# Moving the clears, the expert weights and the pad rows in SP's program, and the rank products and last scores of layer 1 on TensorE

## The chip, the cores and the metric

One NeuronCore of a Trainium2 chip runs the whole program; the metric is the device time in microseconds (us). PE is TensorE, DVE VectorE, ACT ScalarE, POOL GpSimd and SP SyncE, which here only issues DMAs.

## The reference

Two layers over a batch of 8 sequences of 256 tokens with 128 channels; the context has 64 tokens a sequence. Each layer is a cross-attention with 16 heads of 8 channels and a mixture of experts. Layer 0 has 16 experts with 256 hidden units and two experts a token; layer 1 has 8 experts with 512 hidden units, also two a token.

```python
x = x + _L0_xattn_ref(_layernorm(x), ctx, Wq, Wk, Wv, Wp, bp)      # softmax(q k^T * SCALE) v, then @ Wp + bp
x = x + _L0_ffn_ref(_layernorm(x), Wg, bg, bias, W1, b1, W2, b2)   # top 2 of 16, relu(x W1 + b1) W2 + b2
x = x + _L1_xattn_ref(_layernorm(x), ctx, ctx, pad_mask, subsq_mask, ...)
x = x + _L1_ffn_ref(_layernorm(x), Wg, W1, b1, W2, b2)             # top 2 of 8, gelu, CAPACITY = 256 a choice
```

## The kernel before, in words

Every engine has its own program, written out in order by hand, and the engines meet at semaphores. Nothing is scheduled by a tool: an instruction that waits holds up everything behind it on its engine.

Both attention layers run in rounds, one batch after another, each engine walking through a list of (stage, lead) for round i (`steps`). In a round, batch i gets its transposed scores (`scores_T`, four parts u), the values product (`values`) and the output transposes (`o_transpose`), while batch i+1 gets its scores for the row maxima (`scores`), batch i+2 its queries (`q_product`), batch i-1 is normalised and sent, and batch i-2 gets its place in the experts' input (`ranks`). The queries of a batch are split into three bf16 parts and copied by SP into a stacked tile `qst` with six DMAs (`q_rows`, three of `qh`, two of `qm`, one of `ql`); `scores` of that batch wait until all six have landed. `q_rows` of batch i+2 is issued in round i, so PE reads it at the start of round i+1.

Beside these rows SP issues in the rounds of layer 0: the loads of x, the clears of the experts' input in DRAM (`clear`, 512 KB each; the first two must have landed before POOL scatters batch 0), the small weights of layer 1, and for each pair of experts four weight DMAs (`ffn_weights`) and one DMA of pad rows into layer 1's experts' input (`fill`). All eight pairs must be in before the experts of layer 0 start; the fills only before layer 1's gathers (POOL waits on `filled`).

After layer 0's attention, 62 blocks of 128 token rows go through the experts (`turn`, `hidden`, `result` on PE, `load_block` and `keep_results` on SP, eight blocks ahead). Layer 0's remaining ranks, the table of blocks and layer 1's first normalisations are mixed in by step number.

In layer 1, DVE works in each round (`second_iteration`) on the division of batch i-1, its residual and moments, on the largest logits, the choice and the counts of batch i-2 (`largest`, `chosen`, `one_hot`, `tally`, `running`; PE's `ranks` waits for the last), on four maxima of batch i+1, then `own_ranks`, Newton steps, the normalised rows `xl`, `rank_sums` and `slots`. ACT runs in order `weights` (the exponentials of batch i), `sums` (batch i), `shares` (batch i-2), `xlT`. POOL scatters batch i-2 with four indirect DMAs (`send_second`) once `slots` and ACT's `shares` of it are there. Rounds 6 to 9 are the drain: no new scores, only what batches 4 to 7 still need. When the last scatter has landed, SP loads the experts' windows (`window_in`), and PE keeps itself busy until then with matmuls on a tile of ones (`warm_up`), 36 of them. The eight experts of layer 1 and the last sums follow.

Of the kernel before, what the change touches and what calls it, by code (L numbers as in the profile page):

```python
# [14 lines left out]
B, S, D = 8, 256, 128  # L15
# [178 lines left out]
def mixture_kernel(nc, a, out):  # L194
    with ExitStack() as ctx:
# [6 lines left out]
        sem = Named()  # L202
# [154 lines left out]
        def steps(L, order, first=-3, end=B + 2):  # L357

            for i in range(first, end):
                for stage, lead, *more in order:  # L360
                    if lead is None:
                        stage(L, i)
                    elif 0 <= i + lead < B:
                        stage(L, i + lead, *more)
# [3 lines left out]
        def _(sp):  # L368
            def load_x(g):
                sp.dma_start(m.x[:, 4 * g:4 * g + 4, :], a["x"].rearrange("b s d -> (b s) d")[2 * g * S:2 * (g + 1) * S, :]  # L370
                             .rearrange("(t p) d -> p t d", p=P)).then_inc(in_x[g], 16)
# [15 lines left out]
                                 (m.b2_0[:, EE * D:(EE + 2) * D], a["L0_ffn_b2"][E].rearrange("e d -> (e d)").partition_broadcast(P))):  # L387
                    sp.dma_start(dst, src).then_inc(sem.in_ffn, 16)

            def fill(L, b):  # L390

                if b == 0:
                    sp.wait_ge(sem.in_place, 16 * 4)
                sp.dma_start(xs1[b * REG1 + UP1 - CAP:b * REG1 + UP1, :].rearrange("(p r) d -> p (r d)", r=2),
                             m.padrow[:]).then_inc(sem.filled, 16)

            def empty_rows(i):

                sp.dma_start(ys1[i * 1024:(i + 1) * 1024, :].rearrange("(p r) d -> p (r d)", r=8),
                             m.zero).then_inc(sem.filled, 16)  # L400

            def clear(h, part):

                sp.wait_ge(sem.zero_ok, 1)
                e = 8 * part
                sp.dma_start(xs0[h].rearrange("(e r) d -> r e d", e=E0N)[0:P, e:e + 8, :],
                             m.zero.rearrange("p (e d) -> p e d", e=8)).then_inc(cleared[h], 16)
# [27 lines left out]

            q_rows(0, 1)
            load_x(2)

            def later(L, i):

                if i == 0:
                    load_x(3)
                    k_rows(0, B // 2, B)
                if i == 1:
                    clear(0, 0)
                    clear(0, 1)
                    for dst, src in ((wk[1][:], a["L1_xattn_Wk"]), (wv[1][:], a["L1_xattn_Wv"]), (m.bk[:], a["L1_xattn_bk"])):
                        sp.dma_start(dst, src).then_inc(sem.in_l1, 16)
                if i == 2:
                    for dst, src in ((m.bv[:], a["L1_xattn_bv"].partition_broadcast(P)), (m.bq[:], a["L1_xattn_bq"]),  # L450
                                     (wq[1][:], a["L1_xattn_Wq"])):
                        sp.dma_start(dst, src).then_inc(sem.in_l1, 16)
                if i in (4, 5):
                    clear(1, i - 4)
                if i == 3:
                    for dst, src in ((m.wg1[:], a["L1_ffn_Wg"]), (m.b1_1[:], a["c_b1T"]), (m.b1_0[:], a["c_b1T0"])):
                        sp.dma_start(dst, src).then_inc(sem.in_late, 16)

            def weight_pairs(L, i):

                for b in ((), (), (0, 1), (2,), (3,), (4, 5), (6,), (7,))[i]:
                    ffn_weights(L, b)
                    fill(L, b)

            steps(0, [(q_rows, 2), (later, None), (weight_pairs, None)], first=0, end=B)

# [20 lines left out]
            for J in range(NB0):  # L487
                ahead = min(J + U, NBH - 1) if J < 26 else min(J + U, NBH + 3) if J < NBH else min(J + U, NB0 - 1)
                while loaded <= ahead:
                    load_block(loaded)  # L490
                    loaded += 1
                if J in (2, 6, 10, 14):
                    empty_rows(J // 4)
                if J == 19:
                    k_rows(1, 0, B)
                if J == 54:
                    q_rows(1, 0)
                if J == 60:
                    q_rows(1, 1)
                if J % NBH % 4 == 3 or J % NBH == NBH - 1:  # L500
                    keep_results(J)
# [33 lines left out]
        def _(pe):  # L535
            mm = pe.matmul

            def warm_up(bank, times):

                for _ in range(times):  # L540
                    mm(bank[:, :], m.onesb[:], m.onesb[:].unsqueeze(1).broadcast_to([P, 4, P]))  # L541
# [248 lines left out]
            def order(L):  # L790
                if L == 0:
                    return [(scores_T, 0, 0), (scores, 1, 0), (router, -2), (scores, 1, 1), (xn_transpose, 2), (scores_T, 0, 1), (q_product, 2),
                            (scores, 1, 2), (att_transpose, -1), (scores_T, 0, 2), (ranks, -2), (scores, 1, 3),
                            (project, -1), (scores_T, 0, 3), (first_half, -2), (max_transpose, 1), (values, 0), (warm_rows, None),
                            (o_transpose, 0), (xl_transpose, -1)]
                return [(scores_T, 0, 0), (scores, 1, 0), (xn_transpose, 2), (scores_T, 0, 1), (scores, 1, 1), (q_product, 2),
                        (scores, 1, 2), (scores_T, 0, 2), (warm_rows, None), (scores_T, 0, 3), (scores, 1, 3), (ranks, -2),
                        (max_transpose, 1), (values, 0), (xl_transpose, -1), (o_transpose, 0), (router, -1)]

            for b in range(2):  # L800
# [82 lines left out]
            for u in range(4):  # L883
                scores(1, 0, u)
            max_transpose(1, 0)
            steps(1, order(1), first=0)
            last_counts()
            warm_up(PA[0], 36)


            def expert_x(e):
# [38 lines left out]
        def _(dve):  # L930
# [93 lines left out]
            def on(b):  # L1024
                return 0 <= b < B
# [169 lines left out]
            def rank_sums(L, b):  # L1195
                n = B * L + b
                dve.wait_ge(sem.own_ok, n + 1)
                at["ranks"] = mark(dve.tensor_reduce(m.rk[:, 2 * b:2 * b + 2, :], m.rt[:, n % 2, :, :, 0:EN[L]], AX.X, ALU.add))
# [129 lines left out]
            def second_iteration(L, i):  # L1328

                done_, add, scored, query, fresh, then_fresh = i - 2, i - 1, i + 1, i + 2, i + 3, i + 4  # L1330
                if on(add):
                    inverse_sums(1, add)
                    divide(1, add)
                if on(done_):
                    largest(1, done_)
                if on(add):
                    residual(1, add)
                if on(done_):
                    chosen(1, done_)
                    one_hot(1, done_)  # L1340
                if on(scored):
                    maximum(1, scored, 0)
                if on(add):
                    add_moments(1, add)
                if on(done_):
                    tally(1, done_)
                if on(add):
                    add_mean(1, add)
                if on(query):
                    bias_query(query)  # L1350
                if on(done_):
                    running(1, done_)
                if on(scored):
                    maximum(1, scored, 1)
                if on(query):
                    rest_query(1, query)
                if on(scored):
                    maximum(1, scored, 2)
                if on(query):
                    low_query(1, query)  # L1360
                if on(scored):
                    maximum(1, scored, 3)
                if on(done_):
                    own_ranks(1, done_)
                if i <= B:
                    newton(1, i)
                late = then_fresh < LATE
                if on(then_fresh) and not late:
                    add_scaled(then_fresh, 0)
                if on(add):  # L1370
                    rows_out(1, add)
                if on(done_):
                    rank_sums(1, done_)
                if on(then_fresh) and not late:
                    add_scaled(then_fresh, 1)
                if on(done_):
                    slots(1, done_)
                if on(add) and add >= PAIRED:
                    second_rows(add)
                if on(fresh) and late:  # L1380
                    shifts(1, fresh)
                if late:
                    add_rows(then_fresh, 0)
                    add_rows(then_fresh, 1)
                if on(then_fresh):
                    fresh_moments(1, then_fresh)
                if on(fresh) and not late:
                    shifts(1, fresh)
                if on(then_fresh):
                    fresh_mean(1, then_fresh)  # L1390
# [688 lines left out]
```

## Time and profile before

| | |
|---|---|
| three runs, median | 338.3 us (338.09 to 339.64) |
| the profiled execution, its own time | 337.33 us |
| its span, first to last instruction | 335.5 us |
| busy PE / DVE / ACT / POOL | 78% / 69% / 54% / 44% of the span |
| mean granted TensorE clock | 0.944 of full speed |

The span is the profile's measure from the first to the last instruction; the time holds 1.8 us more around it. Shares of busy time are averages over stages that are bound by different things, so they say little about what one stage waits for.

### The profile page before, as it was taken

Reading aid. Unit: us, or ns where it says so; the run is one execution under the profiler, and the core shown is the slowest. Engines: PE = TensorE matmul, PEld = TensorE weight load, DVE = VectorE, ACT = ScalarE, POOL = GpSimd, SP = SyncE. Lnnn points to the kernel's source line nnn. Section 1 sums busy time; section 2 is a strip of 40 time slices with the busy share of each in tenths; the row PEclk is TensorE's granted clock in tenths of the full one; section 3 lists DMA queues with packets and bytes.
Section 4 is the critical chain, followed back from the end, with each engine's and each line's share of the span. In section 5 each row is a group of like instructions: output and inputs, shape, how many; then the busy total and the mean of one; then the engine's idle time right before and its main releaser. Section 6 shows DMA issues by size and latency. Waiting matters only on the chain.

```text
span 335.5 us, 7726 instructions
## 1 busy us (share of the span) xinstructions
PE 263.2 (78%) x2153; PEld 198.1 (59%) x2169; DVE 231.8 (69%) x945; ACT 181.2 (54%) x515; POOL 146.5 (44%) x176
## 2 busy tenths in 40 slices
PE   6567899699778989798999777888888468999500
PEld 2435566455558788687989555565655234899500
DVE  7878798678876677577777759999887721234324
ACT  2476767465456746556788465777655220745100
POOL 7260005523463712426870067555555772154600
PEclk9879999989999999999999999999999959999955
DMA  8332466757984555926555326544454114111157
GB/s 197 84 73 78 126 181 187 215 149 199 274 255 140 172 174 152 189 67 157 156 145 142 105 70 212 135 130 140 139 154 144 52 53 110 52 39 42 32 156 235
DMA packets 66906, 46.24 MB, mean 138 GB/s; under 512 B 8624, under 2 KB 62256, under 8 KB 66864
## 3 DMA queue, kind: packets, MB, share of 16 engines
q1 hardware_dynamic: 62048, 37.37, 40.3%
q0 software_dynamic: 3680, 7.71, 8.0%
q10 hardware_dynamic: 1136, 0.66, 0.9%
q8 instruction: 19, 0.31, 0.4%
q14 instruction: 23, 0.19, 0.2%
HBM read 22.01 MB, written 15.84 MB: 113 GB/s over the span
## 4 chain that ended last, share of the span: by engine, by line
PE 42%; DVE 23%; DMA 10%; issue 10%; SPq 4%; ACT 4%; POOL 3%; DVEq 1%; ACTq 1%; POOLq 0%
PE ps L836 7%; PE ps L827 6%; DVE mx L1032 6%; PE ps L904 4%; PE ps L913 4%; DMA qst<-ql 4%; SPq L434 3%; DMA w<-ys 2%; PE ps L618 2%; PE ps L690 2%; PE ps L698 2%; PE ps L817 2%; PE ps L637 2%; PE ps L675 1%; DMA xb<-xs 1%
## 5 line engine op out<-in xcount | busy, mean ns | idle before, releaser
L1901 POOL DMA_INDIRECT xs<-xl,slot x32 | 31.6, 987 | 43.6 <-DVE slot L1203 35.7
L1937 POOL DMA_INDIRECT hT<-ys,yrow x32 | 34.9, 1091 | 34.2 <-issue 27.0
L1032 DVE TENSOR_REDUCE mx<-ps 128x8 bf16<-128x512 f32 x64 | 43.1, 684 | 9.3 <-PE ps L637 9.0
L1829 ACT ACTIVATE oT<-ps,b 128x128 f32<-128x128 f32 x124 | 38.8, 365 | 15.5 <-PE ps L827 13.2
L1738 ACT ACTIVATE pT<-ps 128x512 f32<-128x512 f32 x64 | 37.7, 592 | 15.0 <-PE ps L676 14.1
L836 PE MATMUL ps<-w,oT 128*128 x248 | 40.9, 287 | 1.4 <-ACT oT L1829 0.6
L827 PE MATMUL ps<-xbT,w1b 128*128 128x128 f32 x248 | 38.4, 277 | 1.0 <-DVE yb L1533 0.7
L1926 POOL DMA_INDIRECT xs<-xl,slot x32 | 32.0, 1002 | 13.4 <-issue 7.9
L836 PEld LDWEIGHTS ps<-w,oT 128*128 128x128 f32 x248 | 32.5, 191 | 6.2 <-issue 5.7
L827 PEld LDWEIGHTS ps<-xbT,w1b 128*128 128x128 f32 x248 | 32.8, 192 | 2.4 <-ACT xbT L1673 1.6
L1673 ACT ACTIVATE xbT<-ps 128x128 f32<-128x128 f32 (+1 forms) x70 | 20.1, 288 | 22.8 <-PE ps L817 11.3
L676 PE MATMUL ps<-qst,kst 128*128 128x256 bf16 x128 | 32.0, 277 | 0.0
L637 PE MATMUL ps<-kst,qst 128*128 128x128 bf16 x256 | 24.5, 220 | 7.7 <-DMA qst<-ql 4.4
L1533 DVE TENSOR_TENSOR yb<-ps,b 128x128 f32<-128x128 f32 x62 | 17.9, 288 | 18.1 <-PE ps L836 17.6
L2021 POOL DMA_INDIRECT ys<-yb,xb x16 | 15.6, 977 | 24.9 <-DVE yb L1652 22.2
L637 PEld LDWEIGHTS ps<-kst,qst 128*128 128x128 bf16 x256 | 18.7, 100 | 12.1 <-issue 4.8
L1525 DVE COPY w1b<-w 128x256 f32 x62 | 19.0, 307 | 5.4 <-PE ps L827 3.0
L1882 ACT ACTIVATE hT<-ps,b 128x256 f32<-128x256 f32 x32 | 14.2, 474 | 11.7 <-PE ps L904 11.7
L690 PE MATMUL ps<-pT,vb 128*32 128x256 f32 x256 | 17.2, 384 | 1.5 <-ACT pT L1738 1.4
L817 PE MATMUL ps<-ident,xb 128*128 128x128 f32 x62 | 17.1, 278 | 1.4 <-DMA xb<-xs 1.4
L541 PE MATMUL ps<-onesb 128*128 128x512 bf16 x54 | 17.1, 487 | 1.1 <-DVE onesb L940 1.1
L1992 POOL TENSOR_TENSOR x<-x,bp 128x256 f32<-128x256 f32 x8 | 6.4, 796 | 24.7 <-DMA xs<-hT 24.5
(241 smaller groups left out, 616.7 us busy)
## 6 DMA issues: line engine op xcount, KB each, us to landing
w<-in_L_ffn_W SPq DMA_DIRECT2D x24, 256.0 KB
xb<-xs SPq DMA_DIRECT2D x62, 64.0 KB, 2.9
ys<-yb SPq DMA_DIRECT2D x14, 256.0 KB, 2.8
qst<-qh SPq DMA_DIRECT2D x45, 64.0 KB, 2.6
xs<-hT SPq DMA_DIRECT2D x4, 512.0 KB, 4.4
w<-in_L_ffn_W SPq DMA_DIRECT2D x16, 128.0 KB
ys<-hT SPq DMA_DIRECT2D x4, 512.0 KB, 3.6
w<-ys SPq DMA_DIRECT2D x8, 256.0 KB, 7.1
```

Source lines behind the costliest of these rows:

```text
L637: i = mm(o[:, c * P:(c + 1) * P], m.qst[:, n % 3, 4 * g + c, t * P:(t + 1) * P], m.kst[:, b, 4 * g + c, :, :], start=(L == 0), stop=True, ...
L676: i = mm(o, m.kst[:, b, 2 * u + c, :, :], m.qst[:, n % 3, 2 * u + c, :], start=False, stop=True, skip_group_check=True)
L690: i = mm(PO[r:r + 32, (c // 4) * S:(c // 4 + 1) * S], vb[L][:, b, c, :], m.pT[:, c, :])
L817: pe.transpose(PA[J % 2][:, 0:P], m.xb[:, J % U, 0:D], m.ident[:]).then_inc(sem.bx_ps, 1)
L827: i = mm(to_bank(J)[:, g * P:(g + 1) * P], m.w1b[:, J % 4, g * P:(g + 1) * P], m.xbT[:, J % 2, 0:P])
L836: i = mm(to_bank(J)[:, F0:F0 + D], m.h0[:, J % 2, g * P:(g + 1) * P], m.w2_0[:, g, bass.ds(e * D, D)], start=(g == 0), stop=(g == 1))
L1032: dve.tensor_reduce(m.mx[:, n % 2, u // 2, 8 * (u % 2):8 * (u % 2) + 8], PA[u % 2][:].rearrange("p (h k) -> p h k", h=8), AX.X, ALU.max).t ...
L1738: fn(m.pT[:, 2 * u:2 * u + 2, :].rearrange("p c q -> p (c q)"), PT_[u % 2][:], ACT.Exp, scale=SCALE).then_inc(sem.pT_ok, 1)
L1829: i = fn(m.h0[:, J % 2, g * P:(g + 1) * P], [PT_[0], PT_[1], PO][J % 3][:, g * P:(g + 1) * P], ACT.Relu, bias=m.b1_0[:, bass.ds(e, 1), g])
L1901: pool.indirect_dma_start(xs0[b // SPLIT], bass.IndirectOffsetOnAxis(ap=m.slot[:, 2 * b + t, k:k + 1], axis=0), m.xl[:, b % XLB, 0, t, 0:D ...
L1926: pool.indirect_dma_start(xs1, bass.IndirectOffsetOnAxis(ap=m.slot[:, 2 * b + t, k:k + 1], axis=0), xl[:, k, t, :], None, bounds_check=E1N ...
L1937: pool.indirect_dma_start(m.yl[:, b % 4, k, t, :], None, ys0[b // SPLIT], bass.IndirectOffsetOnAxis(ap=m.yrow[:, 2 * b + t, k:k + 1], axis=0),
```

## The change

It has five parts. (a) The first two clears are issued ahead of the rounds, behind the load of x's third part. (b) Layer 0's rounds 1 and 2 take one pair of experts' weights each, where round 2 took two. (c) The eight fills leave the rounds and are issued at blocks 16 to 23 of the experts. (d) In layer 1, PE's `ranks` stands between `scores_T` 2 and `scores_T` 3, and DVE's `own_ranks`, `rank_sums` and `slots` move ahead of the last maximum and ahead of the Newton steps. (e) In the drain, PE issues the first two `scores_T` of the last batch ahead of `xl_transpose`, `o_transpose` and `router`, DVE takes residual and moments of the batch that is divided ahead of the largest logits of the other, and the last warm-up has 26 matmuls.

```diff
@@ SP
             load_x(2)
+            clear(0, 0)
+            clear(0, 1)
...
                 if i == 1:
-                    clear(0, 0)
-                    clear(0, 1)
...
-                for b in ((), (), (0, 1), (2,), (3,), (4, 5), (6,), (7,))[i]:
+                for b in ((), (0,), (1,), (2,), (3,), (4, 5), (6,), (7,))[i]:
                     ffn_weights(L, b)
-                    fill(L, b)
...
+                if J == 16:
+                    sp.wait_ge(sem.in_place, 16 * 4)
+                if 16 <= J < 16 + E1N:
+                    fill(J - 16)
@@ PE
-                        (scores, 1, 2), (scores_T, 0, 2), (warm_rows, None), (scores_T, 0, 3), (scores, 1, 3), (ranks, -2),
+                        (scores, 1, 2), (scores_T, 0, 2), (ranks, -2), (warm_rows, None), (scores_T, 0, 3), (scores, 1, 3),
...
-            steps(1, order(1), first=0)
+            steps(1, order(1), first=0, end=B - 2)
+            steps(1, order(1)[:-3], first=B - 2, end=B - 1)
+            scores_T(1, B - 1, 0)
+            scores_T(1, B - 1, 1)
+            xl_transpose(1, B - 3)
+            o_transpose(1, B - 2)
+            router(1, B - 3)
+            steps(1, order(1)[4:5] + order(1)[7:], first=B - 1, end=B)
+            steps(1, order(1), first=B)
             last_counts()
-            warm_up(PA[0], 36)
+            warm_up(PA[0], 26)
@@ DVE, second_iteration
                     divide(1, add)
+                if on(add) and not on(scored):
+                    residual(1, add)
+                    add_moments(1, add)
                 if on(done_):
                     largest(1, done_)
...
+                if on(done_):
+                    own_ranks(1, done_)
                 if on(scored):
                     maximum(1, scored, 3)
                 if on(done_):
-                    own_ranks(1, done_)
+                    rank_sums(1, done_)
+                if on(done_):
+                    slots(1, done_)
                 if i <= B:
                     newton(1, i)
```

SP's program in layer 0's rounds 2 and 3: the end of the rows of batch 4, layer 1's small weights, the pairs of weights (w_0 and b_0) with their pad rows, and the first rows of batch 5. Before:

```order
L434 DMA qst<-ql 16x8x256
L452 DMA bv<-in_L_xattn_bv 128x128
L452 DMA bq<-in_L_xattn_bq 128x1
L452 DMA wq<-in_L_xattn_Wq 128x128
L388 DMA w_0<-in_L_ffn_W 128x2x256
L388 DMA w_0<-in_L_ffn_W 128x2x128 x2
L388 DMA b_0<-in_L_ffn_b 128x256
L394 DMA xs<-padrow 128x276
L388 DMA w_0<-in_L_ffn_W 128x2x256
L388 DMA w_0<-in_L_ffn_W 128x2x128 x2
L388 DMA b_0<-in_L_ffn_b 128x256
L394 DMA xs<-padrow 128x276
```

The same stretch of SP's program after the change, up to the rows of batch 5:

```order
L432 DMA qst<-ql 16x8x256
L450 DMA bv<-in_L_xattn_bv 128x128
L450 DMA bq<-in_L_xattn_bq 128x1
L450 DMA wq<-in_L_xattn_Wq 128x128
L388 DMA w_0<-in_L_ffn_W 128x2x256
L388 DMA w_0<-in_L_ffn_W 128x2x128 x2
L388 DMA b_0<-in_L_ffn_b 128x256
L432 DMA qst<-qh 16x8x256 x3
```

Between the two sets of rows stood ten DMAs for experts and pads, and four stand there now.

PE's program in the drain, from the values product of batch 6 (L690) on: xl (L724) is the transpose of batch 5's rows, oT (L698) the output transposes of batch 6, wg (L734) the router of batch 5; then come the transposed scores of batch 7, two rows L675 and L676 for each half of a part, of which the first half of part 0 is shown. Before:

```order
L690 MATMUL ps<-pT,vb 32x256 x8
L724 MATMUL ps<-ident,xl 128x128 x2
L698 MATMUL ps<-ident,oT 128x128 x4
L734 MATMUL ps<-wg,xlT 128x8 x2
L675 MATMUL ps<-mb,sel 128x256
L676 MATMUL ps<-qst,kst 128x256
```

The same stretch after the change; it ends at the ranks of batch 5 (L766 with oh), and part 3 of the scores comes right behind them:

```order
L691 MATMUL ps<-pT,vb 32x256 x8
L676 MATMUL ps<-mb,sel 128x256
L677 MATMUL ps<-qst,kst 128x256
...
L725 MATMUL ps<-ident,xl 128x128 x2
L699 MATMUL ps<-ident,oT 128x128 x4
L735 MATMUL ps<-wg,xlT 128x8 x2
L676 MATMUL ps<-mb,sel 128x256
L677 MATMUL ps<-qst,kst 128x256
L676 MATMUL ps<-mb,sel 128x256
L677 MATMUL ps<-qst,kst 128x256
L766 MATMUL ps<-oh,upper 128x8
```

Eight score products now stand ahead of the three small steps, and the ranks of batch 5 stand ahead of part 3 of the scores, where they stood behind all four parts.

DVE's program in round 7, from the reciprocals of batch 6 to the counts of batch 5 (the second L1166, which `ranks` waits for). Before:

```order
L1096 RECIPROCAL rec<-ps 128x32
L1103 TENSOR_TENSOR att<-ps,rec 128x256
L1120 MAX v<-ps 128x8 x2
L1215 TENSOR_TENSOR x<-x,att 128x256
L1132 MAX_INDEX i<-v,ps 128x8 x2
L1139 TENSOR_TENSOR oh<-iota_e,i 128x4x8
L1045 BN_STATS st<-x 128x6 x2
L1155 TENSOR_TENSOR s<-s,oh 128x2x8
L1050 BN_AGGR mv<-st 128x2 x2
L1166 TENSOR_TENSOR s<-s,oh 128x2x8
```

The same stretch of DVE's program after the change:

```order
L1105 RECIPROCAL rec<-ps 128x32
L1112 TENSOR_TENSOR att<-ps,rec 128x256
L1224 TENSOR_TENSOR x<-x,att 128x256
L1054 BN_STATS st<-x 128x6 x2
L1129 MAX v<-ps 128x8 x2
L1059 BN_AGGR mv<-st 128x2 x2
L1141 MAX_INDEX i<-v,ps 128x8 x2
L1148 TENSOR_TENSOR oh<-iota_e,i 128x4x8
L1164 TENSOR_TENSOR s<-s,oh 128x2x8
L1175 TENSOR_TENSOR s<-s,oh 128x2x8
```

The residual and the moments of batch 6 moved from between the steps of batch 5 to ahead of them; the number of instructions is the same.

## Rows read from the trace of the kernel before

**Rows 1.** page's DMA issues, query rows: count, size, median us to landing

```profile
qst<-qh SPq DMA_DIRECT2D x45, 64.0 KB, 2.6
```

**Rows 2.** timeline of SP, layer 0's rounds: start, us, queue, line, operation

```profile
29.16 1.83 SPq L434 DMA_DIRECT2D qst<-qh  x3
...
41.31 1.22 SPq L406 DMA_DIRECT2D xs<-hT  x2
...
46.26 2.36 SPq L434 DMA_DIRECT2D qst<-qh  x3
...
56.74 0.49 SPq L394 DMA_DIRECT2D xs<-padrow  x1
57.73 1.84 SPq L434 DMA_DIRECT2D qst<-qh  x3
...
60.90 0.61 SPq L434 DMA_DIRECT2D qst<-ql  x1
```

**Rows 3.** timeline of ACT, high part of batch 5's queries

```profile
55.74 0.38 ACT L1673 ACTIVATE qh<-ps 128x256 bf16<-128x256 f32 x1
```

**Rows 4.** timeline of PE, first scores of batch 5, wait ahead

```profile
64.70 0.38 PE L637 MATMUL ps<-kst,qst 128*128 128x128 bf16 x4 [2.17 <-DMA qst<-ql]
```

**Rows 5.** timeline of POOL, first scatter of batch 5, last of all

```profile
263.52 0.99 POOL L1926 DMA_INDIRECT xs<-xl,slot  x1 [1.06 <-issue]
...
277.94 0.97 POOL L1926 DMA_INDIRECT xs<-xl,slot  x1 [0.30 <-issue]
```

**Rows 6.** stretches: length, busy per engine, granted clock, DMA share, GB/s

```profile
66.00:68.00 2.00, 2.00 (x11) 1.40 (x10) 1.75 (x10) 1.29 (x3) 0.00 (x0) 0.50 0.81 252
68.00:70.00 2.00, 2.00 (x23) 1.67 (x22) 1.77 (x5) 1.34 (x4) 0.00 (x0) 0.67 0.24 72
```

**Rows 7.** timeline of POOL, its first wait for the clears

```profile
47.38 0.73 POOL L1992 TENSOR_TENSOR x<-x,bp 128x256 f32<-128x256 f32 x1 [24.53 <-DMA xs<-hT]
```

**Rows 8.** timeline of SP, loads of blocks 28 to 30

```profile
137.44 1.64 SPq L476 DMA_DIRECT2D xb<-xs  x3
```

**Rows 9.** timeline of PE, block 28's transpose, and a wait for DVE

```profile
141.82 0.27 PE L817 MATMUL ps<-ident,xb 128*128 128x128 f32 x1
...
144.46 0.37 PE L592 MATMUL ps<-keep,onesb 64*128 64x512 bf16 x1 [0.22 <-DVE live L997]
```

**Rows 10.** timeline of PE, layer 1's round 2, the wait for xl

```profile
220.00 0.41 PE L724 MATMUL ps<-ident,xl 128*128 128x128 f32 x2 [0.29 <-DVE xl L1241]
```

**Rows 11.** timeline of PE, rounds 6 and 7, warm-up, first expert

```profile
256.28 0.66 PE L698 MATMUL ps<-ident,oT 128*128 128x128 f32 x4 [0.30 <-ACT oT L1673]
...
259.00 0.28 PE L675 MATMUL ps<-mb,sel 128*128 128x256 bf16 x1
...
259.68 0.17 PE L765 MATMUL ps<-oh,upper 128*128 128x8 bf16 x1
...
260.72 1.07 PE L690 MATMUL ps<-pT,vb 128*32 128x256 f32 x16 [0.70 <-ACT pT L1738]
...
272.47 10.41 PE L541 MATMUL ps<-onesb 128*128 128x512 bf16 x36
283.37 0.41 PE L896 MATMUL ps<-ident,xb 128*128 128x128 f32 x2 [0.49 <-DMA xb<-xs]
```

**Rows 12.** timeline of DVE, round 7, from reciprocals to counts

```profile
256.97 0.36 DVE L1096 RECIPROCAL rec<-ps 128x32 f32<-128x32 f32 x1 [1.08 <-PE ps L698]
...
259.40 0.13 DVE L1166 TENSOR_TENSOR s<-s,oh 128x16 bf16<-128x16 bf16 x1
```

**Rows 13.** timeline of ACT, last weights, shares of batch 5

```profile
260.09 0.58 ACT L1738 ACTIVATE pT<-ps 128x512 f32<-128x512 f32 x1
...
262.35 0.22 ACT L1768 ACTIVATE xl<-ee 128x32 f32<-128x32 f32 x1
```

**Rows 14.** stretches ahead of the experts of layer 1

```profile
267.00:276.00 9.00, 5.62 (x24) 2.88 (x25) 3.68 (x21) 2.00 (x4) 7.13 (x10) 0.52 0.18 58
278.00:281.00 3.00, 3.00 (x16) 1.35 (x15) 0.00 (x0) 0.00 (x0) 0.91 (x1) 1.00 0.16 47
```

More of the change, by code:

```diff
@@ L388, in ffn_weights, with fill @@
                     sp.dma_start(dst, src).then_inc(sem.in_ffn, 16)
-            def fill(L, b):
-                if b == 0:
-                    sp.wait_ge(sem.in_place, 16 * 4)
+            def fill(b):
                 sp.dma_start(xs1[b * REG1 + UP1 - CAP:b * REG1 + UP1, :].rearrange("(p r) d -> p (r d)", r=2),
@@ L1333, in second_iteration @@
                     divide(1, add)
+                if on(add) and not on(scored):
+                    residual(1, add)
+                    add_moments(1, add)
                 if on(done_):
                     largest(1, done_)
-                if on(add):
+                if on(add) and on(scored):
                     residual(1, add)
+                if on(add) and not on(scored):
+                    add_mean(1, add)
                 if on(done_):
@@ L1342, in second_iteration @@
                     maximum(1, scored, 0)
-                if on(add):
+                if on(add) and on(scored):
                     add_moments(1, add)
@@ L1346, in second_iteration @@
                     tally(1, done_)
-                if on(add):
+                if on(add) and on(scored):
                     add_mean(1, add)
@@ L1371, in second_iteration @@
                     rows_out(1, add)
-                if on(done_):
-                    rank_sums(1, done_)
                 if on(then_fresh) and not late:
                     add_scaled(then_fresh, 1)
-                if on(done_):
-                    slots(1, done_)
                 if on(add) and add >= PAIRED:
```

## Prediction

> **What bounds the kernel now.** I read the timeline of each engine first, because the shares of busy time (PE 78%, DVE 69%) mix stages with different limits. In layer 0's rounds a loop sets the pace: PE makes the queries of a batch, ACT copies their high part, SP issues six row DMAs, and PE may not start that batch's next scores before the sixth has landed. The reader is to see the loop in its worst turn: ACT has the high part of batch 5 ready at 55.74 + 0.38 = 56.12 [rows 3], SP is still issuing weights and pad rows until 56.74 + 0.49 = 57.23 and starts the rows at 57.73, the last of them at 60.90 [rows 2], and PE, ready at 64.70 - 2.17 = 62.53, starts at 64.70 [rows 4]. From issue to landing such a row takes 2.6 us in the median [rows 1]; here it took up to 64.70 - 60.90 = 3.8 with PE's start in it.
>
> The second place is the drain of layer 1. POOL's scatters run nearly back to back from the first of batch 5 at 263.52 to the last at 277.94 + 0.97 [rows 5]: twelve of them, 11 steps in 14.42 us, 1.31 each. The experts' windows are loaded behind the last one, and PE starts the experts at 283.37 and is the busiest engine until the end. So a delay of the first scatter of batch 5 goes to the end of the kernel one for one, and a gain only if POOL's inputs come earlier too.
>
> **The change part by part.** *(b) and (c), in layer 0's rounds.* Six DMAs leave SP's stretch ahead of batch 5's rows: four of a pair and two pad rows. A pad row's issue took 0.49 and a row's 0.61 [rows 2], so six are about 3 us and at the least 6 x 0.49 = 2.9. SP would be free at 57.23 - 2.9 = 54.3, before the high part is ready at 56.12. The rows of batch 4 started at 46.26, right behind what they waited for; with the same step the rows of batch 5 start at about 56.2, 1.53 earlier, and the last at 59.37. With the landing of before (3.8) PE starts at 63.17, a gain of 1.53. With 2.6 and 0.25 for PE's start it is 62.2, before PE is ready at 62.53, a gain of the whole wait of 2.17. The weights of two pairs were being moved in that stretch and those of one will be, so I lean to the short landing: **-1.9**.
>
> The Trainium skill ("DMA: Bandwidth & Descriptors", section "Anatomy of one DMA") gives a DMA about 2.0 us of fixed cost and its bytes at 436 GB/s; an estimate from that page for 64 KB is 2.15 us, shorter than the 2.6 of the row. By the page the rows are there before PE is, and the sum would have -2.17 in place of -1.9; the row is what was measured, and the sum goes by it.
>
> Behind that wait PE ran at a granted clock of 0.50 from 66 to 68 and 0.67 from 68 to 70, and was busy in all of both stretches [rows 6]. Half speed over about 2 x 1 + 2 x 0.66 = 3.3 us makes PE lose at most 1.65 us. How much of it DVE's and ACT's own work would have taken anyway isn't seen; both were busy 1.3 to 1.8 of each 2 us. If the wait goes, the clock should stay; bounds 0 and -1.65, I take **-0.4**, since these rounds are bound by a loop over several engines rather than by PE alone.
>
> *Round 1.* The pair 0 takes the place of the clears ahead of batch 4's rows: four DMAs, about 2.0, for 1.22 [rows 2]. SP is 0.8 later, of which 0.5 was free ahead of 46.26; the rows go 0.3 later, and PE did not wait for them, so nothing.
>
> *(a) The clears ahead.* They go into SP's free time before batch 2's rows at 29.16 [rows 2], issued at about 25 to 26.2. Before, the first clear was issued at 41.31 and POOL was released by them at 47.38, 6.1 later [rows 2, 7]; now that is about 31, and nobody waits. The danger is the six row DMAs of batch 2 issued meanwhile. Behind the clears of before, three row issues took 2.36 instead of 1.84 [rows 2]. If the rows are issued 0.5 later and land up to 0.7 later, PE is 0 to 1.2 late: **+0.3**.
>
> *(c) The fills at blocks 16 to 23.* SP has a backlog there: the loads of blocks 28 to 30 were issued at 137.44 [rows 8], and block 28 was transposed at 141.82 [rows 9]. Four fills ahead of it, 0.49 each, bring its load to 139.4, and with about 3 us of landing to 142.4. PE waited for DVE at 144.46 anyway, but only 0.22 [rows 9]. So 0 to +1.2 in all, and mostly covered: **+0.2**. POOL needs the fills only before layer 1's gathers.
>
> *(d) Layer 1's rounds.* DVE's rank sums and slots now run ahead of the Newton steps and xl: two small instructions, 0.35 to 0.4. PE waited 0.29 for xl in round 2 [rows 10]; in most rounds it did not. 0 to +0.8, **+0.3**.
>
> *(e) The drain.* In round 7, PE's output transposes of batch 6 stood at 256.28 behind a wait of 0.30 [rows 11]; eight score products at 0.11 come ahead of them, 0.88 - 0.30 = 0.58 late. DVE's division, which started at 256.97 on them, and the counts of batch 5 behind it, which ended at 259.40 + 0.13 [rows 12], go with them: 260.1, or 260.6 if the new order, with residual and moments first, leaves gaps. Before, PE's ranks stood behind all four parts of the scores, at 259.68, and part 3 was at 259.00 [rows 11]. Now part 3 stands behind the ranks, eight products and the counts' arrival: 260.5 to 260.9. ACT's last weights started at 260.09 [rows 13], about 0.5 behind the start that part 3's second half allows; now they start at 261.1 to 261.5, so 1.0 to 1.4 later. The values product, at 260.72 after them [rows 11], ACT's sums behind it and the shares of batch 5 at 262.35 [rows 13] are in line behind, and so is POOL's first scatter of batch 5. I take **+1.2**. Bounds: +1.8 if DVE also loses the two gaps, and -0.9 if the earlier slots close POOL's pause of 1.06 ahead of that scatter [rows 5]; the pause ended with the shares, though, not the slots.
>
> *The shorter warm-up.* The gap from PE's last counts to the first expert was 283.37 - 272.47 = 10.9, of which 36 products took 10.41 and 0.49 was idle [rows 11]. At full clock 16 products touch a stretch of 3 us, two of them only its edges [rows 14], so one is 0.21, and ten fewer take 2.1 us less if the slow ones stay. PE would stand idle 2.2 to 2.6 us right before the experts, as POOL and the load aren't earlier. The wait of 2.17 before 64.70 was followed by about 3.3 us at half clock [rows 4, 6]. With the same here, in experts that PE bounds, up to 1.65 is lost; the experts' first us also wait for loads, so 0 to +1.7, and I take **+1.2**.
>
> The Trainium skill ("TensorE: Matmul & The Clock Gate", section "What's actually happening") says that the throttled state is the default and that activity releases it. By that rule ten idle products are not free even though nobody reads them; by counting instructions alone the term would be 0 and the forecast 1.2 lower. The trace agrees so far as rows 6 show.
>
> Sum: -1.9 - 0.4 + 0.3 + 0.2 + 0.3 + 1.2 + 1.2 = **+0.9**. The profiled execution took 337.33 (span 335.5 and 1.8 around it), so 338.2; the median of the runs stands 0.97 above it, so 339.2. About 0.5%, 1.7 us, can be told from no change.
>
> **The rivals.** *A, faster.* The drain isn't late (ACT's weights are ready in another order, or POOL's pause closes) or the clock doesn't drop, and layer 0 gives more than 1.9. For it: two waits of before are named and removed. Against it: part 3 stands behind DVE's counts in the program itself. Without both drain terms the sum is -1.5, and -2.4 with POOL's pause closed: 336.8 to 335.9 on the scale of the runs. *B, slower by the clock.* One mechanism: the idle 2.2 to 2.6 us before the experts costs a longer stretch at half clock. Before, PE had 0.52 on average from 267 to 276, 9 us long, after short bursts of work with waits between [rows 14]. If the first 7 us of the experts run like that, PE loses up to 3.5 in place of 1.2, and the sum is +3.2: 341.5. It decides when the stretch is over 4 us long. *C, the change doesn't do what it says.* The rows of batch 5 land as late as before, because the transfers and not the issues hold them, or what the loop gains is waited off at another engine in rounds 4 to 7: the sum loses 2.3 and is +3.2: 341.5 also. *D, same by a full clock.* All as forecast, but the clock does not drop: +0.9 - 1.2 = -0.3: 338.0.
>
> **How the numbers follow.** Chances: the forecast (from 338.3 up to 340.5, both drain terms near their value) 0.37, D 0.17, A 0.23, B 0.12, C 0.11. The predicted time is the forecast's, 339.2. Its own range is 338.0 to 340.8. The range reaches down to A's second sum less 0.4 for the clock of layer 0, 335.5, and up to 341.8, B and C with 0.3 more. Faster by over 0.5% is below 336.6: most of A and part of D with a larger gain in layer 0, 0.27. Slower is above 340.0: B, C and the upper part of the forecast, 0.33. The rest is 0.40.
>
> **What would show it.** In the profile after: the rows of batch 5 issued at about the end of ACT's high part, and no wait of 2 us before that batch's scores, with the clock at 1.00 behind it; rows of batch 2 still three in 1.84; no wait for loads at blocks 28 to 31; the first scatter of batch 5 1.2 us later, measured from the start of round 6, and POOL's scatters back to back to the end; the PE idle before the first expert 2.2 to 2.6, and a clock below 1.00 behind it for about 3 us. I am wrong if part 3 does not wait for the ranks, if the first scatter of batch 5 comes no later, or if the gap from the last counts to the first expert is below 8.5 us.

## The result: 1.8% slower, outside the range

| | median of runs | span of the profiled execution | granted clock |
|---|---|---|---|
| before | 338.96 us (338.09 to 339.64) | 335.5 us | 0.944 |
| changed | 344.86 us (343.65 to 346.08) | 344.2 us | 0.922 |

Each kernel has four runs here. The ratio is 1.0176, with a 95% interval of 1.0124 to 1.0227. The forecast was 339.2, the range up to 341.8. A second set of five rounds gave 1.0194 (1.0138 to 1.0251). The times of one kernel spread over 2 to 3% in these sets, before's from 334.95 to 346.61. So each ratio below is taken against runs of before on the same chip, and stretches inside the profiles, most of which repeat better, show where the time went. The a runs and b1 are of one chip, and so are the c, the d and the f runs; between these four sets a difference of two ratios is less sure.

The stretches are measured between starts: v0 to v7 are the values products of rounds 0 to 7, s5 and s15 the first scatter of batch 5 and the last of all. The fourth column holds layer 0's experts. All in us.

| profile | layer 0: v0-v3 | v3-v4 | v7 to layer 1's v0 | layer 1: v4-v5 | v6-v7 | v7-s5 | s5-s15 | first expert to PE's last |
|---|---|---|---|---|---|---|---|---|
| before | 27.36 | 12.75 | 100.74 | 8.97 | 6.22 | 2.80 | 14.42 | 31.69 |
| changed | 27.30 | 10.57 | 101.94 | 12.11 | 7.41 | 3.48 | 15.47 | 34.13 |
| a1_again | 28.62 | 10.61 | 103.03 | 9.93 | 7.41 | 3.66 | 15.52 | 32.91 |
| a2_clears_back | 31.45 | 9.29 | 103.42 | 9.63 | 7.40 | 3.67 | 15.51 | 33.77 |
| a3_warm36 | 28.14 | 9.88 | 103.22 | 9.84 | 7.41 | 3.65 | 15.34 | 31.68 |
| b1_setup_only | 27.89 | 9.59 | 104.42 | 9.07 | 6.22 | 2.80 | 14.37 | 31.69 |
| c1_layer1_rounds | 27.30 | 13.18 | 101.30 | 9.30 | 6.66 | 2.80 | 14.54 | 31.68 |
| c3_ranks_last | 27.31 | 10.56 | 102.20 | 9.04 | 6.19 | 3.65 | 15.39 | 33.97 |
| c4_fills_back | 28.09 | 10.57 | 100.32 | 9.32 | 7.41 | 3.09 | 15.47 | 33.14 |
| d1_filler | 27.30 | 10.57 | 103.73 | 9.86 | 7.41 | 2.80 | 15.08 | 31.69 |
| d2_one_pair_a_round | 29.07 | 9.95 | 100.84 | 9.04 | 6.22 | 2.80 | 14.39 | 31.68 |
| d3_fills_early | 27.84 | 9.59 | 100.09 | 9.59 | 7.41 | 2.85 | 15.46 | 33.36 |
| d4_three_undone | 27.97 | 9.58 | 100.23 | 9.12 | 6.19 | 2.80 | 16.09 | 31.68 |
| f2_and_pe_order | 28.01 | 10.59 | 100.38 | 9.04 | 6.34 | 2.80 | 14.41 | 31.68 |

The profiles of c2_drain_only and f1_setup_two_parts are of executions slower than the rest of their kernel and are left out of the table; in both the stretch from v7 to layer 1's v0 is long (103.70 and 103.99) with the pad rows in the rounds, but PE loses that time at half clock in the first 24 us of it and waits for no rows at block 28.

**What was won** stands where it was expected. The stretches that answer to [rows 6] in the changed kernel:

```profile
66.00:68.00 2.00, 1.96 (x20) 1.60 (x18) 1.63 (x9) 1.10 (x3) 1.69 (x3) 1.00 0.72 171
68.00:70.00 2.00, 1.64 (x25) 1.34 (x22) 1.97 (x6) 1.11 (x4) 0.38 (x1) 1.00 0.57 183
```

The clock is 1.00 in both, where it was 0.50 and 0.67. PE's wait for batch 5's rows, against [rows 4]:

```profile
65.84 0.38 PE L638 MATMUL ps<-kst,qst 128*128 128x128 bf16 x4 [0.79 <-DMA qst<-ql]
```

0.79 is left of 2.17, and v3-v4 is 2.2 us shorter, of which the wait makes 1.4.

**The first loss** is in layer 0's experts. SP's timeline of the changed kernel at the place of [rows 8]:

```profile
130.49 0.45 SPq L392 DMA_DIRECT2D xs<-padrow  x1
131.12 0.33 SPq L473 DMA_DIRECT2D xb<-xs  x1
131.50 0.46 SPq L392 DMA_DIRECT2D xs<-padrow  x1
132.14 0.33 SPq L473 DMA_DIRECT2D xb<-xs  x1
132.52 0.46 SPq L392 DMA_DIRECT2D xs<-padrow  x1
133.16 0.33 SPq L473 DMA_DIRECT2D xb<-xs  x1
133.53 1.39 SPq L392 DMA_DIRECT2D xs<-padrow  x1
135.02 1.87 SPq L412 DMA_DIRECT2D krep<-kh  x3
...
138.88 0.59 SPq L480 DMA_DIRECT2D ys<-yb  x1
139.66 0.41 SPq L473 DMA_DIRECT2D xb<-xs  x1
```

Each fill stands between two loads, four of them ahead of layer 1's key rows (krep) too, and the one at 133.53 took 1.39. Block 28's load starts at 139.66 in place of 137.44, and two more fills stand among the loads of 28 to 30. A fill moves 138 KB, more than twice the 64 KB of a load (the DMA issues from 130 to 148 us):

```profile
xs<-padrow SPq DMA_DIRECT2D x8, 138.0 KB, 3.7
```

On PE, against [rows 9]:

```profile
144.28 0.30 PE L818 MATMUL ps<-ident,xb 128*128 128x128 f32 x1 [2.10 <-DMA xb<-xs]
```

PE starts on block 28's rows 4.6 after their load was issued. The chain that ended last (start, us, what) shows a second transfer that is late there, the kept results, whose buffer DVE waits to write again:

```profile
138.23 0.60 SPq L412
138.83 0.04 issue
138.88 5.11 DMA ys<-yb
144.03 0.40 issue
```

```profile
144.54 0.29 DVE L1547 TENSOR_TENSOR yb<-ps,b 128x128 f32<-128x128 f32 x1 [2.98 <-DMA ys<-yb]
```

Before, the same transfer was issued at 136.66 and landed 4.7 later, ahead of DVE's need. So it is its late issue that made DVE wait, more than its 5.11.

**The second loss** begins in round 7 of layer 1. PE in the changed kernel (the ranks, then the values product, the router, the warm-up and the first expert), against [rows 11]:

```profile
265.00 0.17 PE L766 MATMUL ps<-oh,upper 128*128 128x8 bf16 x1 [2.08 <-DVE s L1175]
...
266.49 1.78 PE L691 MATMUL ps<-pT,vb 128*32 128x256 f32 x16 [0.69 <-ACT pT L1752]
...
280.35 7.45 PE L542 MATMUL ps<-onesb 128*128 128x512 bf16 x26
290.86 0.66 PE L905 MATMUL ps<-ident,xb 128*128 128x128 f32 x2 [3.06 <-DMA xb<-xs]
291.99 3.78 PE L913 MATMUL ps<-xbT,w 128*128 128x256 f32 x8 [0.47 <-ACT xbT L1687]
```

The wait for the counts is 2.08, and the values product behind it takes 1.78 where it took 1.07. The stretches around it, with the columns of [rows 6]:

```profile
261.00:263.00 2.00, 1.88 (x16) 1.34 (x13) 1.11 (x3) 1.42 (x5) 0.99 (x1) 1.00 0.00 0
263.00:265.00 2.00, 0.00 (x0) 0.03 (x1) 1.72 (x14) 1.05 (x3) 1.57 (x3) 1.00 0.21 71
265.00:267.00 2.00, 1.31 (x20) 0.87 (x24) 1.44 (x8) 0.60 (x1) 1.63 (x2) 0.93 0.12 39
267.00:269.00 2.00, 1.92 (x15) 0.55 (x7) 0.60 (x3) 0.69 (x3) 0.24 (x1) 0.50 0.13 35
```

PE did nothing from 263 to 265, and from 267 the granted clock is 0.50, the 1.2 GHz level. POOL, against [rows 5]:

```profile
269.97 0.99 POOL L1940 DMA_INDIRECT xs<-xl,slot  x1 [2.58 <-issue]
...
275.45 0.24 POOL L1924 COPY xl<-ids 128x4 int32<-128x4 int32 x1 [0.23 <-DVE xl L1250]
276.35 0.99 POOL L1940 DMA_INDIRECT xs<-xl,slot  x1 [0.65 <-POOL xl L1924]
```

POOL paused 2.58 ahead of batch 5 (1.06 before), and 0.65 ahead of batch 6 where it had gone on at once, because it now waits for DVE's xl.

**The third loss** is behind the warm-up: 3.06 us of idle PE, then

```profile
291.00:293.00 2.00, 1.53 (x4) 0.95 (x5) 1.47 (x9) 0.38 (x1) 0.00 (x0) 0.50 0.94 258
293.00:295.00 2.00, 2.00 (x6) 1.64 (x5) 0.00 (x0) 0.99 (x3) 0.00 (x0) 0.50 0.52 145
```

### The profile page after: what moved, and what is told of

The parts are those of the page before. It is cut to its first block, busy times and chain, and to the rows that moved or that the text cites. A ratio compares the mean times of both kernels' runs of the same rounds, so it can differ in the third digit from the quotient of the medians.

```text
span 344.2 us, 7706 instructions
## 1 busy us (share of the span) xinstructions
PE 267.3 (78%) x2143; PEld 200.8 (58%) x2159; DVE 234.1 (68%) x945; ACT 181.8 (53%) x515; POOL 145.7 (42%) x176
## 4 chain that ended last, share of the span: by engine, by line
PE 45%; DVE 20%; DMA 11%; issue 9%; SPq 7%; ACT 4%; POOL 2%; ACTq 1%; DVEq 1%; POOLq 0%
PE ps L837 7%; PE ps L828 5%; PE ps L913 5%; DVE mx L1041 5%; SPq L432 4%; PE ps L922 4%; DMA qst<-ql 3%; PE ps L638 3%; DMA ys<-yb 2%; PE ps L619 2%; PE ps L676 2%; PE ps L677 2%; DMA w<-ys 2%; PE ps L691 2%; PE ps L818 2%
## 5 line engine op out<-in xcount | busy, mean ns | idle before, releaser
L638 PE MATMUL ps<-kst,qst 128*128 128x128 bf16 x256 | 25.7, 228 | 5.7 <-DMA qst<-ql 4.0
L638 PEld LDWEIGHTS ps<-kst,qst 128*128 128x128 bf16 x256 | 20.0, 104 | 10.6 <-issue 3.7
L691 PE MATMUL ps<-pT,vb 128*32 128x256 f32 x256 | 17.9, 397 | 1.4 <-ACT pT L1752 1.4
L913 PE MATMUL ps<-xbT,w 128*128 128x256 f32 x64 | 17.5, 422 | 0.9 <-ACT xbT L1687 0.9
L1663 DVE TENSOR_TENSOR yb<-ps,b 128x256 f32<-128x256 f32 x8 | 3.4, 425 | 20.5 <-PE ps L922 20.5
```

The costliest lines, as they stand in the source:

```text
L638: i = mm(o[:, c * P:(c + 1) * P], m.qst[:, n % 3, 4 * g + c, t * P:(t + 1) * P], m.kst[:, b, 4 * g + c, :, :], start=(L == 0), stop=True, ...
L691: i = mm(PO[r:r + 32, (c // 4) * S:(c // 4 + 1) * S], vb[L][:, b, c, :], m.pT[:, c, :])
L913: mm(m.ps[g][:, 0:S], m.w1_1[:, e, g * P:(g + 1) * P], m.xbT[:, e % 2, :]).then_inc(sem.eh_ps, 1)
```

## Experiments

Ratios are to the kernel before; five rounds each. Those of the changed kernel are 1.0176 and 1.0194.

**a1_again**, the changed kernel unchanged.

> The changed kernel once more, to separate what belongs to the program from what one execution happened to do. Theory 1 (program): 5 to 6 us slower than before again, with the waits of the first profile in their places: 2.1 us for block 28's rows at 144.28, half clock in the drain and in the first experts, and row DMAs of batch 7 that take 3.2 us for three. Theory 2 (chance): the half-speed stretch in round 0 (28 to 31 us, 2.6 us in all at the first values product) and the slow row issues of batch 7 (3.24 us, and 3.1 us of delay behind them) are of that execution alone; the time spreads over 2 us and a second profile shows at least one of the two gone, with a span nearer 340.

Measured 1.0194 (1.0138 to 1.0251). Both theories hold in part. The waits for block 28 (1.63 here) and for the counts are there again, as are both half-clock stretches. What went is the 3.24 us for three row issues in round 4 (2.70 here, 1.84 in a3) and most of v4-v5's 12.11; and v0, at 33.87 in the first profile, was 31.91. So 4.1 us of the first profile's 8.7 us of longer span did not repeat, though v0-v3 and layer 0's experts took 2.4 more here; this span is 342.4, 6.9 longer than before's.

**a2_clears_back**

```diff
-            clear(0, 0)
-            clear(0, 1)
             def later(L, i):
...
                 if i == 1:
+                    clear(0, 0)
+                    clear(0, 1)
```

> The changed kernel with the two clears back in round 1 of layer 0. If the clears ahead of the rounds cost the 2.6 us seen at the first values product, this is about 2.5 us faster than the changed kernel. If that delay is the clock of the start (1.0 of it was there before the clears were issued), it is within 1 us of the changed kernel.

1.0200 (1.0139 to 1.0260), the same. But v0-v3 is 31.45: clears and pair 0 now share round 1, the rows of batch 4 are late, and PE waits:

```profile
55.84 0.58 PE L638 MATMUL ps<-kst,qst 128*128 128x128 bf16 x4 [1.23 <-DMA qst<-ql]
```

The granted clock is 0.50 from 56 to 62 behind it. The wait that (b) takes out of round 4 comes back in round 3 unless (a) empties round 1. The clears ahead are what makes (b) work, and they cost no more than the time can show.

**a3_warm36**: `warm_up(PA[0], 36)` in place of 26.

> The changed kernel with the last warm-up back at 36 products. If PE's 3.06 us of idle time ahead of the experts bring the half clock behind it, the first experts run at full clock here and the kernel is 1.5 to 3.5 us faster than the changed one. If the half clock comes from the thin work of the drain before it, products or not, it is the same within 0.7 us. The part changed first by my forecast was worth 1.2 us.

1.0105 (1.0064 to 1.0146), 0.9% better; the first theory. The first expert comes after 1.18 us of idle time, the clock is 1.00 there, and the experts take 31.68 us again in place of 32.9 to 34.1 in the profiles with 26 products.

```profile
290.50 0.41 PE L905 MATMUL ps<-ident,xb 128*128 128x128 f32 x2 [1.18 <-DMA xb<-xs]
291.38 1.99 PE L913 MATMUL ps<-xbT,w 128*128 128x256 f32 x8 [0.47 <-ACT xbT L1687]
```

**b1_setup_only**: the kernel before with (a), (b) and (c).

> The kernel before with the SP parts alone: clears ahead, one pair of weights a round, fills at blocks 16 to 23; layer 1 and the drain as before. By the forecast of these parts (-2.3 + 0.3 + 0.2) it is 1.8 us faster than before, about 337. By the first profile after (2.2 us won at batch 5's rows, 1.9 lost at block 28) it is within 0.7 us of before, or 2 us slower if the clears cost round 0 what they seemed to.

0.9986 (0.9938 to 1.0034). v3-v4 gave 3.2 us, and the experts took 3.7 back. That is the second reading; the interval by itself does not exclude the first, 1.8 us faster (0.9947).

**c1_layer1_rounds**: the kernel before with (d) alone.

> The kernel before with part (d) alone: ranks between scores_T 2 and 3 on PE, own_ranks, rank_sums and slots earlier on DVE, in all rounds of layer 1. By the forecast of (d) it is 0.3 us slower. Theory 1 (the ranks' place makes the drain late): part 3 of round 7 waits for the counts, about 0.5 to 1 us more from the values product of round 6 to that of round 7, and about 1 us more in round 5 for the rows of batch 6: 1.5 to 2.5 us slower. Theory 2 (the drain's own edits do it): no more than 0.5 us slower.

1.0101 (1.0055 to 1.0146), 1.9 to 5.0 us. The profile shows 0.33 in v4-v5 and 0.44 in v6-v7, part 3 waiting 0.55 for the counts, and the clock stays at 1.00 in round 7. The mechanism is that of the first theory, but the stretches that (d) touches give only 0.9 us (with 0.15 in v5-v6). Where the rest comes from is not shown.

**c2_drain_only**: the kernel before with (e) alone, 36 products.

> The kernel before with part (e) alone, the warm-up at 36: first scores of batch 7 ahead of the output transposes of batch 6, residual and moments first on DVE; the ranks stay behind part 3. Theory 1: part 3 no longer waits for the counts, so the values product of round 7 comes no later than before (6.2 us behind that of round 6) and the total is the same within 1 us, if not 0.5 faster. Theory 2: the later output transposes and the later counts cost by themselves, and this is 1.5 us or more slower.

1.0013 (0.9984 to 1.0043), the first theory: with the ranks behind part 3 the drain's own edits do no harm that the time shows (at most 0.43%, 1.5 us).

**c3_ranks_last**

```diff
-                        (scores, 1, 2), (scores_T, 0, 2), (ranks, -2), (warm_rows, None), (scores_T, 0, 3), (scores, 1, 3),
+                        (scores, 1, 2), (scores_T, 0, 2), (warm_rows, None), (scores_T, 0, 3), (scores, 1, 3), (ranks, -2),
```

> The changed kernel with one edit undone, the place of the ranks on PE. Theory 1 (the ranks ahead of part 3 hold PE about 2 us in round 7, and the clock falls behind that wait): the values product of round 7 is 6.2 to 6.5 us behind that of round 6 in place of 7.41, at full clock (1.07 us in place of 1.93), POOL's scatters follow each other without pauses, and the kernel is 2 to 3 us faster than the changed one. Theory 2 (clock and pauses come from elsewhere): it wins 1.2 us at most.

1.0082 (1.0050 to 1.0114), 0.9 to 1.1% better. v6-v7 is 6.19 and v4-v5 9.04, so both of those losses are the ranks' place. But the half clock and POOL's 3.65 stayed: the ranks, now ahead of the values product, wait 1.59, and PE is nearly empty before them all the same.

```profile
261.00:263.00 2.00, 0.41 (x13) 0.30 (x11) 1.46 (x13) 1.25 (x4) 1.70 (x3) 1.00 0.21 71
263.00:265.00 2.00, 1.97 (x20) 0.69 (x18) 1.74 (x10) 0.03 (x1) 1.47 (x3) 0.51 0.12 39
```

**c4_fills_back**: each `fill` back behind its pair of weights.

> The changed kernel with the fills back in the rounds of layer 0, each behind its pair of weights. Theory 1 (the fills at blocks 16 to 23 delay SP's loads): the wait of 1.6 to 2.1 us for block 28's rows goes, layer 0's experts take about 100.8 us from values product to values product, as before, in place of 101.9 to 103.4, and the kernel is 1.2 to 2.5 us faster than the changed one. Theory 2 (that stretch varies by itself): the wait stays or the stretch stays near 103. The rounds of layer 0 should lose nothing by 0.49 us more of SP's time in each.

1.0146 (1.0102 to 1.0189). The interval overlaps with the changed kernel's, so the profile decides: no wait for block 28's rows, and 100.32 us for the experts.

**d1_filler**: 36 products at the end, and

```diff
-            steps(1, order(1)[4:5] + order(1)[7:], first=B - 1, end=B)
+            scores_T(1, B - 1, 2)
+            warm_up(PA[0], 8)
+            steps(1, order(1)[8:], first=B - 1, end=B)
```

> The changed kernel with the last warm-up at 36, and with eight products on the tile of ones put into PE's wait of 2.08 us for the counts in round 7. It is compared with the version that has the 36 alone. Theory 1 (the half clock in the drain follows from that empty stretch): the values product of round 7 takes 1.07 us in place of 1.93, the first scatter of batch 5 starts 2.8 us behind it in place of 3.65, the twelve scatters take 14.5 in place of 15.4, so 1.7 to 1.9 us less; the wait itself stays, 7.4 us between the two values products. Theory 2 (the clock falls for another reason, or POOL's pauses have another source): nothing of it changes.

1.0053 (1.0010 to 1.0096) against 1.0105 for a3; the intervals overlap, so the time does not show a gain. In the profile the wait is filled, and the values product is at full speed:

```profile
263.43 1.89 PE L542 MATMUL ps<-onesb 128*128 128x512 bf16 x8
265.67 0.17 PE L766 MATMUL ps<-oh,upper 128*128 128x8 bf16 x1 [0.35 <-DVE s L1177]
267.16 1.07 PE L691 MATMUL ps<-pT,vb 128*32 128x256 f32 x16 [0.69 <-ACT pT L1754]
```

The granted clock stays at 1.00 for 13 us behind v6, where in the six profiles with an empty wait of 2.08 it fell 6.7 to 8.3 us behind v6. v7-s5 is 2.80 as before, v6-v7 still 7.41. What the fall costs depends on when it comes: v7-s5 is 3.48 to 3.67 in four of the six, 3.09 in c4 and 2.85 in d3, where it came last. s5-s15 fell only to 15.08, so 0.66 of it is not the clock.

**d2_one_pair_a_round**: the kernel before with (b), pad rows with their pairs.

> The kernel before with one edit: layer 0's rounds 1 and 2 take one pair of weights each, each with its pad rows as before. Theory 1 (the one useful part of the change): from the values product of round 3 to that of round 4 it takes 9.6 to 10.6 us in place of 12.75, nothing later is worse, and the kernel is 1.5 to 2.5 us faster than before. Theory 2 (the time won there is given back at the next rounds or in the experts): within 0.7 us of before.

1.0021 (0.9975 to 1.0067), the second theory: 2.8 us won in v3-v4, 1.7 lost in v0-v3, by a wait of 1.63 for batch 4's rows, as in a2.

**d3_fills_early**

```diff
-                if J == 16:
+                if J == 5:
                     sp.wait_ge(sem.in_place, 16 * 4)
-                if 16 <= J < 16 + E1N:
-                    fill(J - 16)
+                if 5 <= J < 5 + E1N:
+                    fill(J - 5)
```

> The changed kernel with the fills at blocks 5 to 12 in place of 16 to 23. Theory 1 (SP's backlog between blocks 16 and 27 is what they cost): at 5 to 12 SP has the time, the wait for block 28's rows goes, layer 0's experts take about 100.8 us, and it is 1.5 to 2.2 us faster than the changed kernel. Theory 2 (the transfers cost, wherever they are): the stretch stays at 102 to 103, with the wait at another block.

1.0059 (1.0016 to 1.0102). The same eight transfers, and 100.09 us: the place costs, not the transfers by themselves. What at blocks 16 to 23 does the harm, SP's late issues or 1.1 MB more of traffic beside the key rows, is not separated.

**d4_three_undone**: the edits of c4, c3 and a3 together.

> The changed kernel with three things undone at once: fills back in the rounds, ranks back behind part 3, the last warm-up back at 36. What is left of the change is the clears ahead, one pair a round, and the orders of the drain and of DVE. Theory 1 (these three are the loss): 1 us slower to 2 us faster than before, with half clock in round 7 still there for about 0.8 to 1.9 us, since the ranks stand ahead of the values product and wait. Theory 2 (the losses are of other parts): still 1% slower than before.

0.9952 (0.9909 to 0.9995). Without the three parts the kernel is no slower than before. The drain still loses time, hidden by what (a) and (b) win: s5-s15 is 16.09 here, 1.67 more than before.

**f1_setup_two_parts**: the kernel before with (a) and (b).

> The kernel before with two edits: the clears ahead of the rounds, and one pair of weights a round, each with its pad rows. Theory 1 (layer 0's gain is real once the fills stay where they were): the values product of round 4 comes 9.6 to 10.6 us behind that of round 3 in place of 12.75, layer 0's experts take about 100.7, layer 1 and the drain are those of before (6.2, 2.8, 14.4), and the kernel is 2 to 3 us (0.6 to 0.9%) faster than before. Theory 2 (some of it is given back later): within 0.3% of before.

0.9910 (0.9874 to 0.9946), the first theory.

**f2_and_pe_order**: f1 with PE's part of (e).

> The two edits of the run beside it, and PE's order in the drain (the first scores of batch 7 ahead of the output transposes of batch 6), with DVE's order as before and the ranks behind part 3. Theory 1 (DVE's order makes POOL's pauses): the twelve scatters take 14.4 to 14.6 us, as in the run beside it, and both take the same time. Theory 2 (PE's order makes them, by the later output transposes): 15.1 to 16.1, and 0.7 to 1.7 us slower than the run beside it.

0.9892 (0.9844 to 0.9939), and s5-s15 is 14.41: POOL's pauses are not of PE's order, which leaves DVE's. f1 and f2 beat both kernels; the difference between them is within their intervals.

## Why the prediction was wrong

The sign and the two forces were right (won at batch 5's rows, lost in the drain and ahead of the experts), the size was not: +0.9 forecast, +5.9 measured. Three steps failed: what the fills do to layer 0's experts, the clock and POOL's pauses in the drain, and the ranks' place in layer 1's rounds.

- **Batch 5's rows and the clock behind them, -2.3**: right in sum. -2.2 in both profiles of the changed kernel, up to -3.2 in others. It is split otherwise: the rows were issued when ACT had them ready, but PE still waited 0.79, so 1.4 is the wait (1.9 forecast) and 0.8 what stands behind it (0.4).
- **Clears ahead, +0.3**: v0-v3 is 27.3 to 28.6, on average 0.5 longer. v0 itself is at 31.9 to 33.9 with the clears ahead and at 31.3 to 32.7 without, about 0.8 more on average; in four of eleven profiles with them the clock was 0.50 from 28 to 30, in none of the five without. Whether the clears bring that is not shown. "Nothing" for round 1 holds only because (a) frees it; what (b) is worth without (a) the prediction does not price, and a2 and d2 show no gain. (a) alone was not run.
- **Fills at blocks 16 to 23, +0.2, at most +1.2**: wrong, and the largest miss. Seven profiles with them take 101.9 to 104.4 us from v7 to layer 1's v0, 103.1 on average; seven without take 100.1 to 101.3, 100.6 on average: +2.6. PE waited 1.63 to 2.38 for block 28's rows in all seven, and at most 0.17 in any other. The time of the issue was nearly right (139.66, 139.4 forecast). The step that failed is what follows it: "about 3 us of landing" was 4.6, so the wait of 2.10 was not covered by one of 0.22 for DVE; and the kept results, which the prediction left out, went out 2.2 later (138.88, before 136.66) and held DVE for 2.98. The Trainium skill ("DMA: Bandwidth & Descriptors", section "Anatomy of one DMA") has 2.0 us and the bytes at 436 GB/s for a DMA that GpSimd issues, an estimate of 2.6 for these 256 KB; here SP issued it, the chain's 5.11 differs, and it decides. The prediction's 2.15 for a query row, which SP issues too, comes from the same place; the rows' median is 2.6.
- **Layer 1's rounds, +0.3**: too small. The sum priced DVE's side of (d) alone and the ranks' place on PE at nothing. v4-v5 is 0.3 to 1.0 longer with the ranks' new place (3.1 in the first profile, with its slow issues) and 9.04 to 9.12 with the old one, and v5-v6 is 0.15 longer. In most of these PE waits 0.45 to 0.75 for batch 6's rows. Why they come too late there is not shown, nor why c1's time is worse than its stretches.
- **The drain, +1.2**: v6-v7 is 7.41 against 6.22, +1.19, as worked out. What failed is that POOL's first scatter of batch 5 would follow at the old distance and that POOL would go on from there without pauses. With the eight score products done early, PE had nothing for 2.08 us, a wait whose clock the sum put at nothing, and the clock fell: v7-s5 +0.7 and +0.9 in the two profiles of the changed kernel, +0.05 to +0.9 over six. And DVE hands over xl later, for which POOL waits: s5-s15 +1.05, of it about 0.66 by that (d1, f2). Part (d) alone gives 0.12 of this (c1, 14.54); the rest comes with (e)'s order on DVE, alone or together with (d)'s, which no profile in the table separates. Together +1.9 that the sum lacked.
- **The shorter warm-up, +1.2, at most +1.7**: right in mechanism and nearly in size. Ten fewer products took 3.0 less in the first profile (10.41, then 7.45) and not 2.1, and the idle time is 2.16 to 3.71, not 2.2 to 2.6. PE's part of the experts is 1.2 to 2.4 longer, 1.9 on average over six profiles. But 20 us of POOL and DVE follow PE's last product, and from the first expert to the end of the span it is 53.3 on average in the six profiles with 26 products and 51.8 in the eight with 36, so +1.5 reaches the end. The Trainium skill ("TensorE: Matmul & The Clock Gate", section "What's actually happening") calls the throttled state the default that activity releases; the trace agrees, with 0.50 behind the waits of 2.08 and 3.06 above. Not every wait does it: behind 1.18 in a3 and behind 1.14 in f2's drain the clock stayed at 1.00.

With the measured values, some of the changed kernel's profiles and some averages, the sum is -2.2 + 0.5 + 2.6 + 0.9 + 0.15 + 1.2 + 0.8 + 1.05 + 1.5 = +6.5, against 5.9 and 6.6 (1.94% of 339) measured; v0 is not in it. Rival B named a mechanism that was at work, the clock behind an empty PE. It was at work in round 7 too, where no rival had it.

## What to carry to other kernels

An instruction moved to "where nothing is needed yet" must be read against everything queued behind it on that engine: eight DMAs of about 0.45 us each on SP cost 2.6 us at one place and nothing eleven blocks earlier. Work pulled ahead of a wait makes the wait emptier; on TensorE price the wait and the clock behind it. Filling it with products kept the clock here, though no gain in the time was clear of the noise. When one edit removes a wait, try it with and without its companions: here (b) alone gave nothing, (a) and (b) together 0.9%, and three other parts hid it.

## What was not expected of the hardware

Eight products on ones in a wait of 2.08 us kept the clock at 1.00, and the sixteen products behind it took 1.07 us. With the wait left empty they took 1.78 to 1.93 in four profiles, but 1.39 and 1.15 in two others, where the clock fell about 1 us later. A nearly empty wait of 1.59 us was followed by half clock within 2.3 us in c3 and d4, but not in c2. Single DMA issues on SP, 0.33 to 0.6 us as a rule, took 1.4 us and more now and then (three rows in 3.24 in place of 1.84), in different places in different executions.
